# A two-layer mixture of experts around chunked attention: the second layer's first half is routed as two runs of eight row tiles (steps 10 and 12) in place of one of sixteen (step 12)

## The chip, the core and the metric

The kernel runs on one core of a Trainium2 chip. The metric is the device time of one execution in microseconds. Three executions of the kernel before gave 783.9, 779.76 and 784.71 us, median 783.9 us. A fourth execution was recorded by the hardware profiler; it took 776.22 us.

## The reference, cut to what matters

Two sequences ("halves") of 2048 tokens with 128 channels each, all in float32, go through a feed-forward layer, an attention layer and a second feed-forward layer with the same weights.

```python
x = x + 0.5 * ffn(layernorm(x))      # layer 0
x = x + attn(layernorm(x))           # chunked linear attention, 16 heads, chunks of 128 tokens
x = x + 0.5 * ffn(layernorm(x))      # layer 1, the same function

def ffn(x):
    h = x + layer_norm_1(x) @ attn_w.T
    t = layer_norm_2(h)
    top_vals, top_idx = top_k(t @ gate_w.T, 2)      # two of eight experts for each token
    rw = softmax(top_vals)
    # each token's two experts: out += rw * (silu(t @ gate.T) * (t @ up.T)) @ down.T
    return h + out
```

## The kernel before

**Tiles and groups.** A row tile is 128 tokens: 16 in a half, 32 in all. Four row tiles are a group, and groups are numbered through both layers: 0 to 3 and 4 to 7 are the halves in layer 0, 8 to 11 and 12 to 15 the halves in layer 1.

**A layer's front.** For each group the kernel normalizes, projects (`proj`), normalizes again, and forms the logits of the eight experts. Then a *run* of groups is routed (`route_pick`, `route_counts`, `run_totals`, `slot_bases`, `slot_ranks`, `slot_numbers`, `route_shares`, `tile_ends`, `tile_table`): a chain of small VectorE (DVE) operations, most of which wait for the one before, with two matmuls in the middle (`count`, L1588 and L1589) that count the picks of each expert. The result is, for each row and each of its two experts, a slot in a table in memory (`slot_rows`), and a table of expert tiles (`tile_word`). GpSimd (POOL) then scatters the run's rows into their slots, one indirect DMA for each row tile and pick (`scatter`, L586).

**Runs before.** `RUN_GROUPS` has seven: four of two groups in layer 0, and in layer 1 one of four groups (run 4, half 0, sixteen row tiles) and two of two groups (runs 5 and 6, half 1, eight row tiles each). `positions` gives the expert tiles that a run can open: 0 to 31 for run 4, then from 25 on for run 5 and from 41 on for run 6. With runs of eight it gives a layer's runs the tiles from 0, 9, 25 and 41 on.

**Expert tiles.** A layer has 72 expert tiles of 128 slots, worked on in order. SyncE (SP) loads for each its rows (`xs`), its row tags (`back`) and its expert's gate and up weights (`wst`, four buffers); at the first tile of each run it waits until all rows of the run are scattered (`s_scat`) and the run's table is there (`s_table`). From the fifth tile on it also waits until TensorE (PE) is done with the tile four places earlier. PE transposes the rows (L1639), runs the gate and up matmuls (L1651) and the down matmuls (L1666); ScalarE (ACT) does `xsT` and the silu (L753), DVE the product (L1260) and the scaling by the share (L1274, `ys`); POOL scatters the result back (`y_rows`, L602).

**Attention.** Between the layers `attention_steps` runs steps n = -2 to 16, each with one pair of 128-token chunks in its core (0 to 7 are half 0, 8 to 15 half 1). Every engine has the step's work written out in a fixed order. On DVE a step begins with `normalize` (L1357), then the masking of the first chunk's scores (L1394), the head norms, `kv_blocks` (L1404), an update of the state, `group_norm` (L1427), `rw` (L1469), the second chunk's mask, the residual add (L1489), `kw` (L1493) and a second update. The chunk output on PE (L1710) waits for the mask.

**Layer 1's front inside attention.** `FRONT` starts groups 8 to 13 in steps 4, 6, 8, 9, 11 and 13; each takes three steps (`front`, `front_mid`, `front_end`), so the logits of groups 8, 9, 10 and 11 are there in steps 6, 8, 10 and 11. Step 10 holds the middle of group 11 and the end of group 10; step 12 the middle of group 12 alone. `ROUTE` says in which step a run is routed: before, run 4 in step 12. In that step DVE does both picks just before the second mask, the copy of the counts after it, and all that follows at the step's end (L1438 on); PE counts before its second chunk output (L1795); ACT takes an Exp of the gap between the two logits (`top_exp`, L706).

**After attention.** In step 16 PE begins layer 1's first expert tile (`tile(1, -1, ...)`, a transpose that waits for the load of `xs`). POOL's order there is: `scatter(4)`, then `rows_and_backs(1, (5, 6))`, which puts the scatter of the next run after 3 results and that of the last after 20. Run 5 is routed in expert steps 1 to 8 (`route_parts(5, 1)`), groups 14 and 15 are normalized and routed in steps 6 to 28.

Of the kernel before, what the change touches and what calls it, by code (L numbers as in the profile page):

```python
# [11 lines left out]
P = 128  # L12
# [3 lines left out]
T = SEQ // P  # L16
GROUP = 4
G = T // GROUP
E = 8
# [43 lines left out]


FRONT = {4: (2, 0), 6: (2, 1), 8: (2, 2), 9: (2, 3), 11: (3, 0), 13: (3, 1)}
ROUTE = {12: 4}

RING = 28


RUN_GROUPS = ((0, 1), (2, 3), (4, 5), (6, 7), (8, 9, 10, 11), (12, 13), (14, 15))
LAYER_RUNS = ((0, 1, 2, 3), (4, 5, 6))
FRONT_RUNS = 2
BACKS = ((10, 22), (3, 20))
LATE = RUN_GROUPS[-1][0] % G
# [30 lines left out]
def pair_parts(g, turn, stats=None):  # L106

    a, b = g, g + 1
    pe = {turn: (("n1_turn", a), ("n1_turn", b)), turn + 2: (("project", a), ("project", b)),
          turn + 7: (("n2_turn", a), ("n2_turn", b)), turn + 9: (("logits", a), ("logits", b)),  # L110
          turn + 11: (("count", run_of(a)),)}
    act = {turn + 1: (("n1_out", a), ("n1_out", b)), turn + 4: (("roots2", a), ("roots2", b)),
           turn + 5: (("n2_rows", a),), turn + 6: (("n2_rows", b),), turn + 8: (("n2_out", a), ("n2_out", b)),
           turn + 11: (("top_exp", run_of(a)),)}
    dve = {turn + 2: (("add_proj", a),), turn + 3: (("add_proj", b),), turn + 4: (("scale", a), ("scale", b)),
           turn + 9: (("logits", a), ("logits", b), ("first_pick", run_of(a))),
           turn + 10: (("second_pick", run_of(a)),), **slot_parts(run_of(a), turn + 11)}
    if stats is not None:
        act[stats + 2] = (("roots", a), ("roots", b))
        act[stats + 4], act[stats + 5] = (("h_out", a),), (("h_out", b),)  # L120
        dve[stats], dve[stats + 1] = (("stats", a),), (("stats", b),)
        dve[stats + 3] = (("apply", a), ("apply", b))
    return pe, act, dve


def route_parts(run, pick):

    pe = {pick + 2: (("count", run),)}
    act = {pick + 2: (("top_exp", run),)}
    dve = {pick: (("first_pick", run),), pick + 1: (("second_pick", run),), **slot_parts(run, pick + 2)}  # L130
    return pe, act, dve
# [8 lines left out]
    return steps_of  # L140


_FRONTS = ((pair_parts(4, 0), pair_parts(6, 12, 5)), (route_parts(5, 1), pair_parts(14, 11, 6)))
PE_PARTS, ACT_PARTS, DVE_PARTS = ([in_steps(*(parts[i] for parts in layer)) for layer in _FRONTS] for i in range(3))


# [65 lines left out]
def macaron(nc, x_in, consts_in, cols_in, rows_in, bonus_in, weights_in, gate_in, wg_in, wu_in, wd_in, out):  # L212
    with ExitStack() as ctx:
        def sb(name, shape, dt=F32):
            return ctx.enter_context(nc.sbuf_tensor(name, shape, dt))
# [60 lines left out]
        share1 = sb("share1", [P, HALVES * T])  # L276
        ids = sb("ids", [P, TOP, HALVES * T], I32)
        back = sb("back", [P, TILES, 2])
        ones_et = {n: sb(f"ones_et{n}", [P, E * n]) for n in (T // 2, T)}
        over = sb("over", [P, E, T])  # L280
        (total, tiles_e, some, some_sum, rest, rest_sum, open_at, later, fresh, row_0, jump_1, jump_2, room, limit_2,
         word, filled, open_e) = (
# [90 lines left out]
        s_logc = sem("logits_copied")  # L373
# [173 lines left out]
        @block.gpsimd  # L547
        def _(pool):
            link = Chain(pool, s_pool)
            tagged = Chain(pool, s_tag)  # L550
            link.step(pool.memset(empty, 0.0))
            link.wait()
            pool.iota(empty[:, :, C + 1].bitcast(I32), [[1, FILL_ROWS]], base=TOP * TOKENS,
                      channel_multiplier=FILL_ROWS).then_inc(s_zero, 1)
            for k in range(TOP):
                link.step(pool.iota(ids[:, k, :], [[P, HALVES * T]], base=k * TOKENS, channel_multiplier=1))
            pool.memset(vz[:], 0.0).then_inc(s_vz, 1)
            link.wait()

            def tag(run, k, part):  # L560

                t0, n = run_tiles(run)
                half, own = own_rows(run)
                a, b = part * n // 2, (part + 1) * n // 2
                words = slice(own.start + a, own.start + b)
                if k:
                    pool.wait_ge(s_first[run][part], 16 * (n // 2))
                    tagged.step(pool.tensor_copy(tag_words(half, 0)[:, words], share1[:, t0 + a:t0 + b]))
                elif run >= 4:
                    for r in (2 * half, 2 * half + 1):  # L570
                        pool.wait_ge(s_scat[r], 16 * run_tiles(r)[1])
                tagged.step(pool.tensor_copy(tag_words(half, 1)[:, words].bitcast(I32), ids[:, k, t0 + a:t0 + b]))  # L572
                tagged.wait()

            def rows(run, i):

                t0, n = run_tiles(run)
                half, own = own_rows(run)
                k, t = i // n, i % n
                if i == 0:  # L580
                    pool.wait_ge(s_filled[run // 4], 16 * FILL)
                    pool.wait_ge(s_slot, run + 1)
                    pool.wait_ge(s_share, run + 1)
                if t % (n // 2) == 0:
                    tag(run, k, t // (n // 2))
                ins = pool.indirect_dma_start(  # L586
                    slot_rows[run // 4], bass.IndirectOffsetOnAxis(slot[:, k, t0 + t:t0 + t + 1], 0),
                    n2r[half][:, own.start + t, :], None)
                ins.then_inc(s_scat[run] if k else s_first[run][t // (n // 2)], 16)

            def scatter(run):
                for i in range(TOP * run_tiles(run)[1]):
                    rows(run, i)

            def scatter_back(layer, n):

                base = layer * TILES
                pool.wait_ge(s_yc, base + n + 1)
                if base + n >= 4:

                    pool.wait_ge(s_back[(base + n) % 4], 16 * ((base + n) // 4))
                pool.indirect_dma_start(  # L602
                    y_rows, bass.IndirectOffsetOnAxis(back[:, n, 1:2].bitcast(I32), 0),
                    ys[:, n % RING, :], None).then_inc(s_back[(base + n) % 4], 16)

            def combine(run, g):

                layer, half = RUNS[run]
                t0 = half * T + g * GROUP
                xg = X[:, t0:t0 + GROUP, :]  # L610
                hg = H[:, t0:t0 + GROUP, :]
                link.step(pool.tensor_scalar(hg, hg, 0.5, None, ALU.mult))
                link.wait()
                link.step(pool.tensor_tensor(xg, xg, hg, ALU.add))
                link.wait()
                pool.wait_ge(s_got[g % 2], 16 * TOP * (run * G // 2 + g // 2 + 1))
                link.step(pool.tensor_tensor(xg, xg, Y[:, g % 2, 0], ALU.add))
                link.wait()
                pool.tensor_tensor(xg, xg, Y[:, g % 2, 1], ALU.add).then_inc(s_comb, 1)

            def rows_and_backs(layer, runs):

                done = 0
                for run, upto in zip(runs, BACKS[layer]):
                    for n in range(done, upto):
                        scatter_back(layer, n)
                    scatter(run)
                    done = upto
                for n in range(done, TILES):
                    scatter_back(layer, n)  # L630

            scatter(0)
            scatter(1)
            rows_and_backs(0, (2, 3))
            for g in range(G):
                combine(1, g)
            scatter(4)
            rows_and_backs(1, (5, 6))


        @block.scalar
        def _(act):
# [155 lines left out]
            def attention():  # L798
                act.wait_ge(s_vz, 1)

                def step(n, p):
# [54 lines left out]
                    if prep:  # L856
# [7 lines left out]
                        act.activation(gT[:, q], bank[6][:, AT:2 * AT], ACT.Silu).then_inc(s_vg, 1)  # L864
                    if n in ROUTE:
                        top_exp(ROUTE[n])
                    if front is not None:
# [40 lines left out]
        def _(dve):  # L908
# [475 lines left out]
            def attention():  # L1384
# [49 lines left out]
                def step(n, p):  # L1434
                    ahead, prep, close = n + 2 < NA, 0 <= n + 1 < NA, 1 <= n
                    core = 0 <= n < NA
                    front, front_mid, front_end = fronts_at(n)
                    run = ROUTE.get(n)  # L1438
                    q = 1 - p
# [69 lines left out]

                attention_steps(step)  # L1510

            for n in (T // 2, T):
                link.step(dve.memset(ones_et[n][:], 1.0))
            link.wait()
            for n in (T // 2, T):
                link.step(dve.memset(by_expert(ones_et[n], n)[:, :, 0:1], 0.0))
            dve.wait_ge(s_small, 16 * 6)
            decays()
# [11 lines left out]
        def _(pe):  # L1530
# [145 lines left out]
            def attention():  # L1676
# [38 lines left out]
                def step(n, p):  # L1715
                    ahead, prep, close = n + 2 < NA, 0 <= n + 1 < NA, 1 <= n
                    core = 0 <= n < NA
                    front, front_mid, front_end = fronts_at(n)
# [72 lines left out]
                    if prep:  # L1791
                        for a in range(AG):
                            mm = pe.transpose(bank[7][:, AT + a * C:AT + (a + 1) * C], kT[:, q, a * P:(a + 1) * P], ident)
                        mm.then_inc(s_kp, 1)
                    if n in ROUTE:  # L1795
                        pe.wait_ge(s_logc, RUN_GROUPS[ROUTE[n]][-1] + 1)
                        if front_mid is not None:
                            pe.wait_ge(s_h, front_mid + 1)
                        count(ROUTE[n], bank[5])
                    if core:  # L1800
# [79 lines left out]
```

## Time and profile before

| what | value |
|---|---|
| profiled execution | 776.22 us |
| its span, first to last instruction | 774.4 us (1.8 us lie around it) |
| median of three other executions | 783.9 us (779.76 to 784.71) |
| PE busy | 656.8 us, 85% of the span |
| DVE busy | 496.8 us, 64% |
| ACT busy | 380.3 us, 49% |
| POOL busy | 299.9 us, 39% |
| mean granted TensorE clock | 0.965 of full speed |

Busy time is an average over stages: layer 0 up to about 315 us, attention from there to about 540 us, layer 1 from there to the end. A row of the timeline shows the start, the duration from the first to the last instruction merged into it, engine, line, operation, output and input, the count, and in brackets how long the engine had been idle before and what ended that idle time. Operations that do not depend on each other overlap a little, so the distance of two starts says more about cost than one duration.

### The profile page before, as it was taken

How to read it: one execution, taken by the hardware profiler on the slowest of the kernel's cores; microseconds unless marked ns; L12 is line 12 of the kernel's file. 1: busy time of each engine (PE TensorE's matmuls, PEld its weight loads, DVE VectorE, ACT ScalarE, POOL GpSimd, SP SyncE). 2: the span in 40 equal slices, each digit the busy share in tenths (PEclk: the TensorE clock that was granted, in tenths of full speed). 3: DMA queues.
4: the chain of work that ended last, by engine and by line, in shares of the span. 5: the costliest groups of instructions: out<-in, count | busy, mean ns of one | idle time of the engine just before them, and what ended most of it. 6: DMA issues, size and time to landing. Idle time of an engine off the chain costs nothing.

```text
span 774.4 us, 19574 instructions
## 1 busy us (share of the span) xinstructions
PE 656.8 (85%) x5996; PEld 601.2 (78%) x5997; DVE 496.8 (64%) x1607; ACT 380.3 (49%) x798; POOL 299.9 (39%) x339
## 2 busy tenths in 40 slices
PE   0533999999999997999898797496889999999992
PEld 0522999999999996677676676374889999999992
DVE  3677667575333784788889878976486483333474
ACT  3554485643333434565757665263455653333330
POOL 1034661767753434800000000276137627753331
PEclk9999999999999999999999899599799999999996
DMA  9922866768887893100000000011668768887895
GB/s 307 381 104 69 251 190 209 227 202 256 260 256 239 250 317 97 56 2 1 3 2 1 2 2 1 12 52 49 198 205 263 233 208 255 264 255 240 281 322 171
DMA packets 120677, 129.51 MB, mean 167 GB/s; under 512 B 33552, under 2 KB 76688, under 8 KB 120464
## 3 DMA queue, kind: packets, MB, share of 16 engines
q1 hardware_dynamic: 99408, 103.62, 44.4%
q0 software_dynamic: 8704, 17.97, 6.4%
q10 hardware_dynamic: 12480, 6.87, 3.0%
q8 instruction: 43, 0.70, 0.4%
q14 instruction: 42, 0.34, 0.1%
HBM read 98.77 MB, written 29.64 MB: 166 GB/s over the span
## 4 chain that ended last, share of the span: by engine, by line
issue 30%; PE 16%; POOL 8%; DMA 2%; DVE 1%; SPq 0%; POOLq 0%; ACTq 0%; DVEq 0%
PE score_banks L1651 8%; PE bank L1666 5%; POOL slot_rows L586 4%; POOL y_rows L602 4%; PE bank L1651 2%; DMA Y<-y_rows 1%; PE score_banks L1639 1%; DMA y_rows<-ys,back 0%; DMA slot_rows<-n,slot 0%; DMA back<-slot_rows 0%; DVE bn L921 0%; PE bank L1565 0%; PE bank L1579 0%; DVE shared L1260 0%; DVE ys L1274 0%
## 5 line engine op out<-in xcount | busy, mean ns | idle before, releaser
L1651 PE MATMUL score_banks<-xsT,wst 128*128 128x128 f32 x1728 | 219.6, 278 | 0.0
L1651 PEld LDWEIGHTS score_banks<-xsT,wst 128*128 128x128 f32 x1728 | 208.0, 195 | 0.0
L602 POOL DMA_INDIRECT y_rows<-ys,back x144 | 143.0, 993 | 151.4 <-DVE ys L1274 127.2
L1666 PE MATMUL bank<-wd,shared 128*128 x1152 | 152.8, 276 | 5.5 <-DVE ys L1274 5.5
L746 ACT ACTIVATE xsT<-score_banks,cols 128x128 f32<-128x128 f32 x144 | 65.7, 456 | 185.3 <-PE score_banks L1639 182.6
L1666 PEld LDWEIGHTS bank<-wd,shared 128*128 128x128 f32 x1152 | 140.2, 192 | 6.6 <-issue 6.6
L586 POOL DMA_INDIRECT slot_rows<-n,slot x128 | 124.5, 973 | 40.5 <-issue 30.5
L753 ACT ACTIVATE shared<-score_banks 128x512 f32<-128x512 f32 x144 | 85.9, 596 | 54.1 <-PE score_banks L1651 54.0
L572 POOL COPY n<-ids 128x4 int32<-128x4 int32 (+1 forms) x28 | 5.6, 200 | 267.3 <-DVE slot L1154 196.8
L1260 DVE TENSOR_TENSOR shared<-shared,bank 128x512 f32<-128x512 f32 x72 | 49.4, 687 | 70.6 <-PE bank L1651 61.2
L1260 DVE TENSOR_TENSOR shared<-shared,score_banks 128x512 f32<-128x512 f32 x72 | 49.3, 685 | 65.6 <-PE score_banks L1651 50.0
L1394 DVE TENSOR_TENSOR shared<-score_banks,wm 128x1024 f32<-128x1024 f32 x64 | 75.2, 1216 | 6.7 <-PE score_banks L1687 6.7
L1651 PE MATMUL bank<-xsT,wst 128*128 128x128 f32 x576 | 76.1, 275 | 0.0
L1274 DVE TENSOR_SCALAR ys<-bank,back 128x128 f32<-128x128 f32 (+1 forms) x144 | 50.2, 349 | 31.3 <-PE bank L1666 21.2
L1651 PEld LDWEIGHTS bank<-xsT,wst 128*128 128x128 f32 x576 | 70.1, 192 | 0.0
L1639 PE MATMUL score_banks<-consts,xs 128*128 128x128 f32 x144 | 40.4, 281 | 15.6 <-DMA back<-slot_rows 15.4
L1710 PE MATMUL bank<-shared,vz 128*32 128x128 f32 x1024 | 35.7, 281 | 9.3 <-DVE shared L1394 9.3
L1710 PEld LDWEIGHTS bank<-shared,vz 128*32 128x32 f32 x1024 | 26.8, 112 | 14.6 <-DVE shared L1394 12.1
L1687 PE MATMUL score_banks<-rx,kT 32*128 32x512 f32 x256 | 37.4, 655 | 0.0
L1639 PEld LDWEIGHTS score_banks<-consts,xs 128*128 128x128 f32 x144 | 21.2, 147 | 17.7 <-issue 14.8
L690 ACT ACTIVATE n<-H,shift,rstd 128x128 f32<-128x128 f32 x64 | 26.3, 485 | 13.7 <-DVE shift L976 13.7
L677 ACT ACTIVATE H<-X,shift,rstd 128x128 f32<-128x128 f32 x64 | 26.3, 482 | 13.2 <-DVE n L945 13.1
(199 smaller groups left out, 943.4 us busy)
## 6 DMA issues: line engine op xcount, KB each, us to landing
wst<-in_wg SPq DMA_DIRECT2D x144, 256.0 KB
wst<-in_wu SPq DMA_DIRECT2D x144, 256.0 KB
slot_rows<-Y SPq DMA_DIRECT2D x18, 520.0 KB, 9.4
xs<-slot_rows SPq DMA_DIRECT2D x144, 64.0 KB
Y<-y_rows ACTq DMA_DIRECT2D x22, 256.0 KB, 5.4
Y<-y_rows SPq DMA_DIRECT2D x10, 256.0 KB, 3.4
back<-slot_rows SPq DMA_DIRECT2D x144, 1.0 KB
y_rows<-ys,back POOLq DMA_INDIRECT x144
```

Source lines behind the costliest of these rows:

```text
L586: ins = pool.indirect_dma_start(slot_rows[run // 4], bass.IndirectOffsetOnAxis(slot[:, k, t0 + t:t0 + t + 1], 0), n2r[half][:, own.start + ...
L602: pool.indirect_dma_start(y_rows, bass.IndirectOffsetOnAxis(back[:, n, 1:2].bitcast(I32), 0), ys[:, n % RING, :], None).then_inc(s_back[(b ...
L746: act.activation(xsT[:, 1 - k2, :], bank[0][:, 0:P], ACT.Identity, bias=col("ln2_b"), scale=col("ln2_g")).then_inc(s_xT, 1)
L753: act.activation(sg[:, k2, :], bank[1 + k2][:], ACT.Silu).then_inc(s_sg, 1)
L1260: dve.tensor_tensor(hidT[:, k2, :], sg[:, k2, :], bank[3 + k2][:], ALU.mult).then_inc(s_hid, 1)
L1274: dve.tensor_scalar(ys[:, bass.ds(turn(n - 1, near - 1), 1), :], bank[5][:, 0:C], back[:, bass.ds(n - 1, 1), 0], None, ALU.mult).then_inc( ...
L1394: dve.tensor_tensor(att[:, c, own, :], score_banks[:, h * 1024:(h + 1) * 1024].rearrange("p (h i) -> p h i", i=P), wm[:, own, :], ALU.mult ...
L1639: pe.transpose(bank[0][:, 0:P], xs[:, k4, :], ident).then_inc(s_xp, 1)
L1651: mm = pe.matmul(bank[1 + 2 * m + k2][:, c * P:(c + 1) * P], wst[:, w4, m, c * P:(c + 1) * P], xsT[:, k2, :], start=True, stop=True)
L1666: mm = pe.matmul(bank[5][:, 0:C], hidT[:, 1 - k2, c * P:(c + 1) * P], wd[:, bass.ds(at + c * P, C)], start=(c == 0), stop=(c == CH - 1))
L1687: mm = pe.matmul(bank[q][:], kT[own, p, c * P:(c + 1) * P], rx[own, p, c].rearrange("p l i -> p (l i)"), start=True, stop=True)
L1710: mm = pe.matmul(bank[4][32 * q:32 * q + 32, c * P:(c + 1) * P], vz[:, p, c, q, 32 * l:32 * l + 32], att[:, c, q * HQ + l, :], start=False ...
```

## The change

Layer 1 gets four runs of two groups, as layer 0 has. Run 4 is now groups 8 and 9, routed in step 10; run 5 is groups 10 and 11, routed in step 12; the runs of half 1 become 6 and 7. POOL scatters runs 4 and 5 one behind the other ahead of `rows_and_backs`. The vector of ones for sixteen row tiles goes. PE's count waits for the logits of the group that ends in the same step, since both use PSUM bank 5: in step 10 that is group 10, whose logits DVE copies after the second mask; the copy of the counts therefore comes after that too.

```diff
-ROUTE = {12: 4}
+ROUTE = {10: 4, 12: 5}
...
-RUN_GROUPS = ((0, 1), (2, 3), (4, 5), (6, 7), (8, 9, 10, 11), (12, 13), (14, 15))
-LAYER_RUNS = ((0, 1, 2, 3), (4, 5, 6))
+RUN_GROUPS = tuple((2 * r, 2 * r + 1) for r in range(8))
+LAYER_RUNS = ((0, 1, 2, 3), (4, 5, 6, 7))
...
-_FRONTS = ((pair_parts(4, 0), pair_parts(6, 12, 5)), (route_parts(5, 1), pair_parts(14, 11, 6)))
+_FRONTS = ((pair_parts(4, 0), pair_parts(6, 12, 5)), (route_parts(6, 1), pair_parts(14, 11, 6)))
...
-        ones_et = {n: sb(f"ones_et{n}", [P, E * n]) for n in (T // 2, T)}
+        ones_et = {n: sb(f"ones_et{n}", [P, E * n]) for n in (T // 2,)}
...
             scatter(4)
-            rows_and_backs(1, (5, 6))
+            scatter(5)
+            rows_and_backs(1, (6, 7))
...
-            for n in (T // 2, T):
+            for n in (T // 2,):
                 link.step(dve.memset(ones_et[n][:], 1.0))
             link.wait()
-            for n in (T // 2, T):
+            for n in (T // 2,):
                 link.step(dve.memset(by_expert(ones_et[n], n)[:, :, 0:1], 0.0))
...
                     if n in ROUTE:
-                        pe.wait_ge(s_logc, RUN_GROUPS[ROUTE[n]][-1] + 1)
+                        pe.wait_ge(s_logc, RUN_GROUPS[ROUTE[n]][-1] + 1 if front_end is None else front_end + 1)
```

## Rows read from the trace of the kernel before

**Rows 1.** Windows: stretch, length, busy us of each engine (instructions), PEclk, DMA share, GB/s.

```profile
485.50:501.00 15.50, 6.12 (x51) 3.72 (x50) 14.30 (x65) 1.05 (x4) 2.65 (x4) 0.50 0.03 9
...
540.00:551.00 11.00, 5.42 (x27) 5.10 (x28) 0.65 (x2) 3.61 (x7) 0.00 (x0) 0.53 0.54 163
...
586.00:700.00 114.00, 114.00 (x1025) 114.00 (x1024) 55.83 (x168) 52.22 (x98) 67.05 (x77) 1.00 0.81 245
```

**Rows 2.** Timeline of POOL: the first instruction and the last DMA of scatter(4).

```profile
497.23 0.20 POOL L572 COPY n<-ids 128x8 int32<-128x8 int32 x1 [169.54 <-DVE slot L1154]
...
538.30 0.96 POOL L586 DMA_INDIRECT slot_rows<-n,slot  x1 [0.30 <-issue]
```

**Rows 3.** Timeline of PE: attention's last chunk output, then layer 1's first tiles.

```profile
538.18 1.08 PE L1710 MATMUL bank<-shared,vz 128*32 128x128 f32 x32 [1.25 <-DVE shared L1394]
543.68 0.45 PE L1639 MATMUL score_banks<-consts,xs 128*128 128x128 f32 x1 [4.42 <-DMA back<-slot_rows]
...
547.04 0.45 PE L1639 MATMUL score_banks<-consts,xs 128*128 128x128 f32 x1 [0.99 <-DMA back<-slot_rows]
547.28 3.39 PE L1651 MATMUL score_banks<-xsT,wst 128*128 128x128 f32 x16
...
554.30 1.95 PE L1651 MATMUL score_banks<-xsT,wst 128*128 128x128 f32 x16
```

**Rows 4.** Timeline of DVE: the routing of sixteen row tiles in step 12.

```profile
481.11 0.28 DVE L1012 TENSOR_REDUCE best<-L 128x16 f32<-128x128 f32 x1
...
484.95 2.35 DVE L1394 TENSOR_TENSOR shared<-score_banks,wm 128x1024 f32<-128x1024 f32 x2
487.22 0.28 DVE L1034 COPY counts<-bank 128x128 f32<-128x128 f32 x1
...
487.62 0.41 DVE L1489 TENSOR_TENSOR X<-X,bank 128x256 f32<-128x256 f32 x1
...
488.57 0.07 DVE L1055 MEMSET filled<- 128x8 f32 x1
...
500.20 0.62 DVE L1357 TENSOR_SCALAR xn<-X,amv,arstd 128x128 f32<-128x128 f32 x2
```

**Rows 5.** Timeline of DVE: the routing of eight row tiles, runs 0 and 1.

```profile
35.58 0.22 DVE L1012 TENSOR_REDUCE best<-L 128x8 f32<-128x64 f32 x1
...
39.92 0.22 DVE L1034 COPY counts<-bank 128x64 f32<-128x64 f32 x1 [1.21 <-PE bank L1589]
...
49.93 0.20 DVE L938 RECIPROCAL rstd<-root 128x8 f32<-128x8 f32 x1
...
67.62 0.22 DVE L1012 TENSOR_REDUCE best<-L 128x8 f32<-128x64 f32 x1
...
72.08 0.22 DVE L1034 COPY counts<-bank 128x64 f32<-128x64 f32 x1 [1.27 <-PE bank L1589]
...
82.26 0.69 DVE L1260 TENSOR_TENSOR shared<-shared,score_banks 128x512 f32<-128x512 f32 x1
```

**Rows 6.** Timeline of DVE: a wait in step 11 and one in step 13.

```profile
457.80 2.35 DVE L1394 TENSOR_TENSOR shared<-score_banks,wm 128x1024 f32<-128x1024 f32 x2 [0.49 <-PE score_banks L1687]
...
508.35 0.42 DVE L1404 TENSOR_TENSOR add<-bank,consts 128x256 f32<-128x256 f32 x1 [1.49 <-PE bank L1772]
```

**Rows 7.** Timeline of ACT: the Exp of step 12, and what follows it.

```profile
484.31 1.28 ACT L706 ACT_TABLE_LOAD   x1
485.60 0.22 ACT L706 ACTIVATE wexp<-gap 128x16 f32<-128x16 f32 x1
489.35 0.38 ACT L811 ACTIVATE sq<-bank 128x256 f32<-128x256 f32 x1 [3.54 <-PE bank L1710]
```

**Rows 8.** Waits of DVE from 456 to 540 us: total, times, longest.

```profile
DVE add L1404 <- PE bank L1772: 5.0, 5, 1.6
DVE shared L1394 <- PE score_banks L1687: 2.6, 3, 1.1
DVE head_rstd L1451 <- ACT yroot L825: 2.4, 4, 1.1
DVE arstd L1381 <- ACT aroot L789: 1.7, 1, 1.7
```

## The prediction

> **What bounds the kernel now.** I read the busy shares first, then windows cut by stage, then the timelines of POOL, PE and DVE around the routing and at the border of attention and layer 1, and last the waits of DVE. PE is busy for 85% of the span, but that share is no answer for the stage that changes. From 586 to 700 us PE is busy in all 114.00 us at full clock: layer 1's steady part is bound by PE [rows 1], and 72 tiles have to pass whatever the run sizes. So what counts is when the first of those tiles can start; what start gains or loses, the end gains or loses.
>
> That start has two conditions. One is attention's own end: the last chunk output runs at 538.18 and is over at 539.26 [rows 3]. The other is run 4's scatter: POOL begins it at 497.23, when DVE has the slots, and its last DMA is issued at 538.30 and over at 539.26 [rows 2]. Both end at the same moment; behind the scatter comes the load of the first tile, so PE waits 4.42 us for it and 0.99 us for the second tile's, and the first gate matmuls start at 547.28, 8.02 us after attention's last output [rows 3]. Around that pause PE has 0.53 of its clock [rows 1], and those first 16 matmuls take 3.39 us where a later tile's take 1.95 [rows 3].
>
> Attention itself, in the steps in question, is bound by DVE. From 485.5 to 501 DVE is busy for 14.30 of 15.50 us and PE for 6.12, at half clock (1.2 GHz) [rows 1]: PE stands still while DVE finishes the routing, since the next step begins with a `normalize` that is queued behind it. So each microsecond of routing on DVE is a microsecond of attention.
>
> **The change part by part.**
>
> *Routing in step 12 before.* Sixteen row tiles: the picks from 481.11 to 484.95 are 3.84 us, the copies of the counts from 487.22 to 487.62 are 0.40, the rest from 488.57 to 500.20 is 11.63 [rows 4]. Together 15.87 us, all in DVE's order.
>
> *Routing of eight row tiles.* Layer 0 does it already. Run 0, which also sets up the layer's tables as run 4 must: picks from 35.58 to 38.71 (39.92 less the idle 1.21) are 3.13, counts and rest from 39.92 to 49.93 are 10.01, together 13.14 us. Run 1, which has run 5's place in its layer and the same tile positions: picks 67.62 to 70.81 are 3.19, the rest 72.08 to 82.26 is 10.18, together 13.37 us [rows 5]. Half the row tiles cost over four fifths of the time, for the chain has about as many dependent operations as before and many of them work on eight experts, not on rows.
>
> *Step 12 after:* 13.37 - 15.87 = -2.50 us. *Step 10 after:* +13.14 us. In step 10 the count comes behind the copy of group 10's logits, so the second mask no longer hides it, as it does in step 12, where 484.95 to 487.22 covers the matmuls [rows 4]. The front's routing shows that gap bare: 1.21 us [rows 5]. I take 1.2, between 0.4 (the two matmuls overlapping PE's other work) and 1.3. Sum on DVE: 13.14 + 1.21 - 2.50 = +11.85 us.
>
> *The steps behind.* Step 11 now starts as step 13 starts today, behind a long routing tail. It loses the wait of 0.49 for the scores, which PE will have ready, and may gain the 1.49 that step 13 shows at L1404, where PE has to work through its projections at half clock first [rows 6]. From -0.5 to +1.5; I take +0.8, nearer to step 13, whose front parts are the same. Step 13's own pause shrinks by 2.5, so its 1.49 may go in part: 0 to -1.5, taken as -0.4. Attention then ends 11.85 + 0.4 = 12.25 us later (bounds 9.05 and 13.45), at about 551.5 in this execution.
>
> *The start of layer 1.* Before, 32 indirect DMAs with their tags took 42.03 us, from 497.23 to 539.26 [rows 2], so 16 take 21. Run 4's slots are ready by 472 (step 11's first mask starts at 457.80 today [rows 6]; plus the 13.14 and 1.21 of step 10), its rows in place by some 496. Run 5's slots come by 500.20 + 11.85 = 512, its rows by some 536. The first tile starts at 551 or later, and run 5 is only needed from tile 9 on. SP, which has nothing else queued, loads four tiles in the middle of attention and waits for PE. So both load waits go: -5.41 us. If PE also keeps its full clock over the border, the first 16 matmuls gain 3.39 - 1.95 = 1.44 [rows 3], and the two transposes before them, 0.45 each, half of that, some 0.45. I take -7.3, between -5.4 (waits alone) and -8.0 (the whole distance to the first gate matmul). What is late next is DVE's and ACT's work of step 16, which is short.
>
> The Trainium skill (TensorE: Matmul & The Clock Gate, "HAM oscillation — how this bites in real kernels") says that a wait long enough lets PE's clock fall to half, so that the work behind the wait starts cold. The trace agrees: 0.50 behind the routing pause, 0.53 behind the load wait [rows 1]. By that rule the change makes two cold restarts in attention of one and takes away the one at the border: +1.5 and -1.4 us here, which is what the steps above hold.
>
> *What costs nothing.* The second Exp and its table load (1.28 + 0.22) come on ACT in step 10 ahead of `sq`; in step 12 ACT still waited 3.54 us behind them for the chunk output [rows 7], and in step 10 that output comes later by the picks; uncovered they would be 1.5 us. The missing memsets lie where DVE waits for its first inputs. Runs 6 and 7 are routed, scattered and placed among the tiles as 5 and 6 were. POOL's later order is the same, so the end of the kernel follows PE as before.
>
> *Sum.* +12.25 - 7.3 = +4.95 us on the profiled 776.22 (span 774.4), which is 781.2. That execution is 7.7 us under the median of the runs shown. I add the difference to the median: 783.9 + 5.0 = 788.9 us. By the bounds it is +9.05 - 8.0 = +1.1 to +13.45 - 5.4 = +8.1, so 785.0 to 792.0 for the forecast alone.
>
> **The rivals.**
>
> *DVE's delay is absorbed (not slower).* From 456 to 540 DVE waits for PE and ACT for 5.0 + 2.6 + 2.4 + 1.7 = 11.7 us [rows 8]. If those engines run ahead while DVE routes in step 10, the waits of the steps behind shrink. Absorbing all gives 12.25 - 11.7 - 7.3 = -6.8 us, 777.1; the sign turns when more than 4.95 of the 11.7 go. For it: PE is done long before DVE in the pause. Against it: most of these waits end with work that DVE itself set off in the same step, and step 13, behind the longest pause of all, has one of 1.49 [rows 6].
>
> *The low clock spreads.* Step 11 takes its full 1.5, step 13 keeps its own, and the first expert tiles still run at half clock, so that only the 5.41 come back: 13.45 - 5.41 = +8.0 us, 791.9. For it: the two stretches of low clock behind pauses [rows 1]. Against it: the pause at the border is gone.
>
> *The start does not come forward.* If something else held the first tile for as long (the load, POOL, SP), nothing would come back: +12.25, 796.2. The margins above, over 50 us for run 4, speak against it.
>
> **How the numbers follow.** Forecast 0.60, absorbed 0.12, low clock 0.22, no earlier start 0.06. A measurement of this kernel can tell about 1%, 7.8 us. Slower by over 1% holds the last rival, over half of the clock rival and a small tail of the forecast: 0.24. Faster by over 1% needs nearly all waits absorbed: 0.04. Within 1%: 0.72. The range goes from 782, which reaches into the absorbed case, to 795, past the clock case; the three runs shown differ by 5 us among themselves, and that lies in it too.
>
> **What would show each step.** After: a route on DVE in step 10 of some 13 us with an idle of about 1.2 before its copy of the counts; one in step 12 of some 13.4; POOL's two scatters of about 21 us each with a pause between them; SP loading four tiles before 505; attention's last chunk output some 12 us later; first gate matmuls 1 to 3 us behind it, with no wait on a load. The prediction is wrong if attention's end moves by under 8 us, if PE still waits at the first tile, or if new waits come between tile 0 and tile 9.

## The result, and the profile after

The changed kernel takes 786.14 us, median of 20 executions (781.11 to 789.8); the kernel before, on the same chips, 781.21 (775.52 to 785.95, 20 executions). The ratio is 1.0064 with a 95% interval of 1.004 to 1.0088: 3 to 7 us slower, some 5 us in the middle. Ratios leave out an execution that lies more than 1.5% above the fastest of the same kernel.

The profiled execution of the changed kernel has a span of 785.1 us, 10.7 more than that of before. Of these, 4.47 arise ahead of step 10, where both kernels do the same work (the profiled execution of the kernel before, 776.22 us, was itself 5.0 us under its median); only the rest is put down to the change. So everything below is measured from the start of step 10. Line numbers behind L638 are one higher than before, and in the experiments higher again by the lines that they add.

Timeline of DVE, the changed kernel: the `normalize` that opens steps 10 to 13, and between them the starts of the two routings' parts and the waits at `kv_blocks` (L1405).

```profile
445.84 0.60 DVE L1358 TENSOR_SCALAR xn<-X,amv,arstd 128x128 f32<-128x128 f32 x2
...
455.44 0.42 DVE L1405 TENSOR_TENSOR add<-bank,consts 128x256 f32<-128x256 f32 x1 [3.74 <-PE bank L1773]
...
457.35 0.21 DVE L1013 TENSOR_REDUCE best<-L 128x8 f32<-128x64 f32 x1
...
460.39 2.35 DVE L1395 TENSOR_TENSOR shared<-score_banks,wm 128x1024 f32<-128x1024 f32 x2
...
464.04 0.22 DVE L1035 COPY counts<-bank 128x64 f32<-128x64 f32 x1 [1.21 <-PE bank L1590]
...
464.31 0.41 DVE L1490 TENSOR_TENSOR X<-X,bank 128x256 f32<-128x256 f32 x1
...
465.27 0.07 DVE L1056 MEMSET filled<- 128x8 f32 x1
...
475.13 0.59 DVE L1358 TENSOR_SCALAR xn<-X,amv,arstd 128x128 f32<-128x128 f32 x2
...
492.66 0.76 DVE L1358 TENSOR_SCALAR xn<-X,amv,arstd 128x128 f32<-128x128 f32 x2
...
500.57 0.42 DVE L1405 TENSOR_TENSOR add<-bank,consts 128x256 f32<-128x256 f32 x1 [2.33 <-PE bank L1773]
...
502.48 0.21 DVE L1013 TENSOR_REDUCE best<-L 128x8 f32<-128x64 f32 x1
...
508.97 0.28 DVE L1070 TENSOR_TENSOR_SCAN cum<-ones_et,counts 128x64 f32<-128x64 f32 x1
...
518.74 0.59 DVE L1358 TENSOR_SCALAR xn<-X,amv,arstd 128x128 f32<-128x128 f32 x2
```

The same instructions in the kernel before (its waits at `kv_blocks` are at L1404; step 13 opens at 500.20 [rows 4]):

```profile
441.37 0.60 DVE L1357 TENSOR_SCALAR xn<-X,amv,arstd 128x128 f32<-128x128 f32 x2
...
450.90 0.42 DVE L1404 TENSOR_TENSOR add<-bank,consts 128x256 f32<-128x256 f32 x1 [3.67 <-PE bank L1772]
...
456.42 0.60 DVE L1357 TENSOR_SCALAR xn<-X,amv,arstd 128x128 f32<-128x128 f32 x2
...
473.06 0.60 DVE L1357 TENSOR_SCALAR xn<-X,amv,arstd 128x128 f32<-128x128 f32 x2
...
479.19 0.42 DVE L1404 TENSOR_TENSOR add<-bank,consts 128x256 f32<-128x256 f32 x1 [0.56 <-PE bank L1772]
```

Routing eight row tiles costs what layer 0 showed: in step 10 the picks take 3.04 us (457.35 to 460.39), the copies 0.27, the rest 9.86, and the idle time before the copies is 1.21, the front's number [rows 5] to the digit. In step 12 the picks take 3.04 (502.48 to 505.52), the copies 0.26 and the rest 9.77 (508.97 to 518.74).

Timeline of PE, the changed kernel: attention's last chunk output and layer 1's first tiles; it answers to [rows 3].

```profile
556.66 1.08 PE L1711 MATMUL bank<-shared,vz 128*32 128x128 f32 x32 [1.24 <-DVE shared L1395]
557.67 0.33 PE L1640 MATMUL score_banks<-consts,xs 128*128 128x128 f32 x1
558.92 0.59 PE L1734 MATMUL bank<-consts,sq 128*128 128x16 f32 x4 [0.91 <-ACT sq L812]
559.36 0.31 PE L1640 MATMUL score_banks<-consts,xs 128*128 128x128 f32 x1
559.50 1.95 PE L1652 MATMUL score_banks<-xsT,wst 128*128 128x128 f32 x16
...
565.08 1.95 PE L1652 MATMUL score_banks<-xsT,wst 128*128 128x128 f32 x16
```

No wait on a load is left: the first transpose follows the chunk output at once, the first gate matmuls start 1.76 us behind its end at 557.74, and they run at full clock, 1.95 us in place of 3.39. SP had loaded four tiles long before (first and last of their issues, and the first of the fifth tile, from SP's timeline), and POOL's two scatters lay at 472.82 to 494.65 and 516.16 to 537.66:

```profile
497.23 0.35 SPq L520 DMA_DIRECT2D xs<-slot_rows  x1
...
507.26 0.39 SPq L526 DMA_DIRECT2D wst<-in_wu  x1
558.23 0.34 SPq L520 DMA_DIRECT2D xs<-slot_rows  x1
```

Set beside each other, with the prediction's terms:

| stretch | before | after | difference | predicted |
|---|---|---|---|---|
| step 10, start to start | 15.05 | 29.29 | +14.24 | +14.35 |
| step 11 | 16.64 | 17.53 | +0.89 | +0.8 |
| step 12 | 27.14 | 26.08 | -1.06 | -2.50 |
| step 13 to the end of the last chunk output | 39.06 | 39.00 | -0.06 | -0.4 |
| attention's end to the third tile's gate matmuls | 15.04 | 7.34 | -7.70 | -7.3 |
| sum | 112.93 | 119.24 | +6.31 | +4.95 |

Behind the third tile 0.4 us come back: up to the transposes of group 14 (585.83 before, 596.23 after) it takes 144.46 us before and 150.39 after, +5.93. From there on both are bound by PE: 115.00 of 115 us busy in the window 596 to 711, as 114.00 of 114 were [rows 1]. The two lines are from PE's timelines, before and after:

```profile
585.83 1.04 PE L1559 MATMUL bank<-consts,n 128*128 128x128 f32 x8
...
596.23 1.04 PE L1560 MATMUL bank<-consts,n 128*128 128x128 f32 x8
```

Windows of the changed kernel: PEclk is the third number from the right.

```profile
463.00:476.00 13.00, 6.62 (x51) 4.31 (x52) 10.77 (x64) 0.75 (x2) 2.32 (x3) 0.50 0.02 5
...
493.00:498.00 5.00, 4.95 (x23) 4.47 (x23) 4.90 (x15) 0.70 (x4) 1.35 (x2) 0.66 0.10 30
507.00:519.00 12.00, 4.92 (x44) 2.80 (x44) 10.94 (x57) 0.93 (x3) 2.04 (x3) 0.50 0.17 54
...
558.00:570.00 12.00, 11.09 (x101) 11.11 (x101) 7.10 (x24) 7.09 (x14) 1.92 (x2) 1.00 0.49 153
596.00:711.00 115.00, 115.00 (x1034) 115.00 (x1033) 56.15 (x168) 52.64 (x100) 67.50 (x77) 1.00 0.79 241
```

Two routings with PE at half clock where there was one, and full clock at the border: as forecast. New is the second line: PE works at half clock at the beginning of step 12 too. In the profile of the kernel before the like stretch of step 12 was at full clock (window of the kernel before):

```profile
473.00:478.00 5.00, 4.77 (x57) 4.26 (x57) 4.89 (x12) 2.26 (x9) 0.00 (x0) 1.00 0.01 3
```

Both follow a pause of PE of about 2.5 us. The kernel before has such a pause at the beginning of step 10 as well, and there PE did fall to half clock: the same four matmuls took 1.00 us in step 10 and 0.59 in step 12 (PE's timeline of the kernel before).

```profile
441.54 1.00 PE L1733 MATMUL bank<-consts,sq 128*128 128x16 f32 x4 [2.44 <-ACT sq L811]
...
473.23 0.59 PE L1733 MATMUL bank<-consts,sq 128*128 128x16 f32 x4 [2.54 <-ACT sq L811]
```

DVE pays for the low clock in step 12 with the wait of 2.33 us at L1405 (500.57 above); before it was 0.56 (479.19). Waits of DVE in steps 11 to 15 of the changed kernel (475 to 558 us: total, times, longest); they answer to [rows 8]:

```profile
DVE add L1405 <- PE bank L1773: 7.9, 5, 2.3
DVE head_rstd L1452 <- ACT yroot L826: 2.9, 4, 1.1
DVE shared L1395 <- PE score_banks L1688: 2.1, 2, 1.1
DVE arstd L1382 <- ACT aroot L790: 1.6, 1, 1.6
```

Together 14.5 us where there were 11.7: the waits did not absorb the longer routing, they grew.

### The profile page after: what moved, and what is told of

The parts are those of the page before. It is cut to its first block and busy times, and to the rows that moved or that the text cites. A ratio compares the mean times of both kernels' runs of the same rounds, so it can differ in the third digit from the quotient of the medians.

```text
span 785.1 us, 19662 instructions
## 1 busy us (share of the span) xinstructions
PE 661.8 (84%) x6000; PEld 604.7 (77%) x6001; DVE 505.2 (64%) x1670; ACT 382.1 (49%) x800; POOL 301.2 (38%) x345
## 5 line engine op out<-in xcount | busy, mean ns | idle before, releaser
L572 POOL COPY n<-ids 128x4 int32<-128x4 int32 x32 | 6.3, 196 | 259.3 <-DVE slot L1155 189.7
```

## The experiments

Times are medians of all executions; ratios are against the kernel before, which ran on the same chip each time. A difference to the changed kernel is taken from the two ratios, and its bounds are an estimate from their two intervals. Every experiment starts from the changed kernel.

**Is the earlier start of layer 1 what comes back?** SP's first load of layer 1 is held until attention's last chunk output.

```diff
                         sp.wait_ge(s_table, run + 1)
+                        if layer and n == 0:
+                            sp.wait_ge(s_av, 2 * NA)
```

> The changed kernel, with SP's first load of layer 1 held back until attention's last chunk output is done. If the earlier start of layer 1 is what gives back half of the added routing, the load wait of PE returns: some 5 us between the last chunk output and the first transpose, half clock behind it, and a time 5 to 7 us over the changed kernel (786.1), so 791 to 793. If the start of layer 1 was never worth anything (hidden by DVE's or ACT's work of step 16 anyway), the time stays at 786.

794.44 us (790.9 to 796.03, 6 executions), ratio 1.0161 (1.0112 to 1.0209): 7.6 us over the changed kernel (3 to 12), where 5 to 7 were expected. A load wait and the half clock behind it are back, though the wait is 3.33 us and not 5 (PE's timeline):

```profile
555.16 1.08 PE L1713 MATMUL bank<-shared,vz 128*32 128x128 f32 x32 [1.25 <-DVE shared L1397]
559.57 0.45 PE L1642 MATMUL score_banks<-consts,xs 128*128 128x128 f32 x1 [3.33 <-DMA back<-slot_rows]
...
563.00 3.62 PE L1654 MATMUL score_banks<-xsT,wst 128*128 128x128 f32 x16
```

From attention's end to the transposes of group 14 it is 45.44 us, against 38.49 in the changed kernel and 46.57 before. So in the profiles all but 1.1 us of the gain at the border is the early load, and the time moves the same way.

**Is DVE's order the path?** The first pick of run 4 is done four more times.

```diff
                     if run is not None:
+                        for _ in range(4 if n == 10 else 0):
+                            route_pick(run, 0)
                         route_pick(run, 0)
```

> The changed kernel, with the first pick of run 4 done five times in place of once in step 10 (the same result). Four more of 1.54 us are 6.2 us on DVE. If DVE's order is the path in these steps, the kernel takes 6 us more, some 792. If later waits of DVE absorb what comes ahead of them, it takes 0 to 2 us more, 786 to 788.

792.3 us (785.74 to 799.01, 6 executions), ratio 1.0114 (1.005 to 1.0178): by the ratios 3.9 us over the changed kernel, with bounds of -1 to 9 that hold both the 6 us of the path and the 0 to 2 of absorption. So the time doesn't decide, but the profile does. Its step 10 lasts 34.37 us (DVE's timeline, the `normalize` of steps 10 and 11):

```profile
445.55 0.60 DVE L1358 TENSOR_SCALAR xn<-X,amv,arstd 128x128 f32<-128x128 f32 x2
...
479.92 0.59 DVE L1358 TENSOR_SCALAR xn<-X,amv,arstd 128x128 f32<-128x128 f32 x2
```

The kernel with the load held back has the same step 10 but for the four picks, waits as long at `kv_blocks` in it (2.33 us in both profiles) and takes 27.89 us: 6.48 us for four picks. The changed kernel's own step 10, 29.29, had a wait of 3.74 there and is no like comparison. Nothing comes back behind: from step 11 to attention's end it takes 82.63 us with the four picks, 82.12 with the load held and 82.61 in the changed kernel. No absorption.

**Does a wait of DVE hide routing that stands ahead of it?** Both picks move ahead of `kv_blocks`.

```diff
+                    if run is not None:
+                        route_pick(run, 0)
+                        route_pick(run, 1)
                     if core:
                         kv_blocks(n)
...
-                    if run is not None:
-                        route_pick(run, 0)
-                        route_pick(run, 1)
                     if core:
                         mask(n, 1)
```

> The changed kernel, with both picks of a run put ahead of DVE's wait for PE in kv_blocks (3.74 us in step 10 and 2.33 in step 12 of the changed kernel's profile) in place of behind it. If that wait is set by PE and ACT, the picks (3.0 us each) hide in it: 3.0 + 2.3 = 5.3 us less, some 781, level with the kernel before. If the wait is set by what DVE itself handed over, the picks only move: 786.

780.44 us (777.62 to 786.65, 12 executions), ratio 1.0004 (0.9968 to 1.0041): 4.7 us under the changed kernel (1 to 8), where 5.3 were expected, and level with the kernel before. The last pick and L1405, in step 10 and in step 12, with no idle time between (DVE's timeline):

```profile
452.51 0.22 DVE L1027 TENSOR_TENSOR both<-pick 128x64 f32<-128x64 f32 x1
452.65 0.42 DVE L1405 TENSOR_TENSOR add<-bank,consts 128x256 f32<-128x256 f32 x1
...
494.73 0.22 DVE L1027 TENSOR_TENSOR both<-pick 128x64 f32<-128x64 f32 x1
494.87 0.42 DVE L1405 TENSOR_TENSOR add<-bank,consts 128x256 f32<-128x256 f32 x1
```

Step 12 shows the hiding by itself. PE begins it at half clock here as in the changed kernel (1.06 us for the first pair of projections), and it takes 23.65 us in place of 26.08: the wait of 2.33 is gone, and of the 3.05 us of picks only the rest is paid. Step 10 shows less than it seems to. It takes 25.02 us in place of 29.29, but in this profile PE ran its beginning at full clock (0.60 us for a pair of projections, 1.06 in the changed kernel), and what L1405 waits for was done at 450.25, some 0.7 us after the picks began at 449.60 (PE's timeline, step 10):

```profile
445.65 0.60 PE L1694 MATMUL bank<-xT,now 128*128 128x256 f32 x2
...
449.64 0.61 PE L1773 MATMUL bank<-consts,yrstd 128*128 128x128 f32 x4
```

So the picks hid some 0.7 us there; the rest of the 4.27 goes with the clock and with a shorter wait for the counts (0.75 us in place of 1.21).

From step 10 to attention's end it takes 105.93 us (before 97.89, changed 111.90), and 38.51 to group 14's transposes: 144.44 in all, 144.46 before. So waits do absorb, but only routing that is placed ahead of them, and no more than their length; the changed kernel has the picks right behind the longest of these waits.

**What does the half clock cost?** PE gets 20 matmuls of no use during the two long pauses.

```diff
+                    if n - 1 in ROUTE:
+                        for _ in range(20):
+                            pe.matmul(bank[5][:, 384:512], ident, ident, start=True, stop=True)
                     if ahead:
                         pe.wait_ge(s_xn, n + 3)
```

> The changed kernel, with 20 matmuls on unused columns of bank 5 put on PE in steps 11 and 13, ahead of its wait for the rows that DVE normalizes behind the routing; their results are not used. They take some 4.5 us at full clock and the pauses are 6.4 and 6.6. If PE's half clock behind the pauses costs time, it goes or shrinks: up to 0.9 us in step 11, 1.8 in step 12, 1.5 in step 13, so 782 to 785. If the clock is off the path, or if the matmuls run at half clock and delay the step, 786 to 790.

786.04 us (781.08 to 790.01, 12 executions), ratio 1.008 (1.0049 to 1.0111): no change that the intervals show. The profile says why this settles little (PE's timeline: the filler in step 13, the first projections behind it, then a chunk output of step 15 and the first gate matmuls):

```profile
510.27 4.71 PE L1739 MATMUL bank<-consts 128*128 128x128 f32 x40
...
518.08 0.60 PE L1694 MATMUL bank<-xT,now 128*128 128x256 f32 x2
...
547.17 1.93 PE L1711 MATMUL bank<-shared,vz 128*32 128x128 f32 x32 [1.65 <-DVE shared L1395]
...
558.59 3.62 PE L1652 MATMUL score_banks<-xsT,wst 128*128 128x128 f32 x16
```

Step 13's projections run at full clock (0.60 us for a pair, 1.06 in the changed kernel), and by the first mask of step 14 it is 1.6 us ahead. In step 11 only the first pair is quicker (0.63 us, then 1.06). But the clock then falls in step 15 and at the first tile, where the changed kernel had full clock, and the gain is gone: 39.16 us from step 13 to attention's end against 39.00. Step 12 began at half clock here too. That the filler caused the later fall is not shown: without any filler, the kernel with early picks waits 2.88 us at L1405 in step 15 (3.02 here, 1.59 in the changed kernel), and the profiles of the three arrangements below, which have none either, show the first gate matmuls at half clock.

What a stretch of half clock costs can be read in step 10, which lies ahead of the filler and is the same work in three kernels. Behind the same pause of 2.44 us PE was at half clock at once in the changed kernel's profile, and only for a later part of the step's beginning in this one and in that with the load held. DVE's wait at `kv_blocks` was 3.74, 2.35 and 2.33 us, and step 10 took 29.29, 27.92 and 27.89. So that difference of clock alone cost 1.4 us on DVE's path.

**Does spreading the rest of the routing pay?** The parts behind the count are taken apart and put ahead of later waits, in three arrangements. All parts keep their order.

```diff
                     if core:
                         mask(n, 0)
+                    if n - 1 in ROUTE:
+                        slot_bases(ROUTE[n - 1])
+                    if n - 2 in ROUTE:
+                        tile_ends(ROUTE[n - 2])
+                        tile_table(ROUTE[n - 2])
...
+                    if run is not None:
+                        route_pick(run, 0)
+                        route_pick(run, 1)
+                    if n - 1 in ROUTE:
+                        slot_ranks(ROUTE[n - 1])
                     if core:
                         kv_blocks(n)
...
                         run_totals(run)
-                        slot_bases(run)
...
-                        tile_table(run)
                     if n in STATS:
...
+                    if n - 1 in ROUTE:
+                        slot_numbers(ROUTE[n - 1])
+                        route_shares(ROUTE[n - 1])
```

> The kernel with early picks, with the rest of each routing taken apart: totals at the end of the step (10, 12), bases ahead of the head norm's wait and ranks ahead of kv_blocks in the next step (11, 13), slot numbers and shares at that step's end, tile ends and table ahead of the head norm's wait in the step behind (12, 14). PE's pauses of 8.9 and 8.8 us go, and with them the half clock behind them; of the 9.8 us of each tail some 4 us hide in DVE's waits. Steps 10 to 12 take some 54 us where the kernel before takes 58.8, steps 13 to 15 some 42 where it takes 39.1, and layer 1's start keeps the 8 us gained: some 10 us under the kernel before, 770 to 774. If the routing's length on DVE alone counts, wherever it stands, it stays level with the early picks, 780.

774.22 us (772.06 to 778.82, 12 executions), ratio 0.9924 (0.9893 to 0.9955): faster than both kernels, 5.9 us under the kernel before by the ratio, though less than the 10 hoped for. Its profile has 135.19 us from step 10 to group 14's transposes (before 144.46). DVE's waits from step 10 to attention's end fell to 5.3 us (all waits; 21.0 in the changed kernel, 17.2 before). The longest three:

```profile
DVE arstd L1382 <- ACT aroot L790: 1.6, 1, 1.6
DVE add L1405 <- PE bank L1777: 1.4, 1, 1.4
DVE shared L1395 <- PE score_banks L1692: 1.1, 1, 1.1
```

Steps 10 to 12 take 53.29 us (before 58.83), step 13 to attention's end 41.79 (39.06). In this profile the first tile ran at half clock again (3.55 us), so 40.11 us lie between attention's end and group 14, 1.6 more than in the changed kernel; it did so in the profiles of the next two arrangements as well (41.56 and 40.23 us).

The same with the picks left behind `kv_blocks`:

> The changed kernel with the tails spread in the same way, but the picks where the changed kernel has them, behind kv_blocks. If waits absorb pieces and the pauses go, the gain of the early picks (5 us) and that of the spread tail add up: 775 to 779. If the two hide in the same waits, it is as fast as the kernel with both.

778.54 us (770.12 to 785.78, 12 executions), ratio 0.9957 (0.9921 to 0.9993): by the ratios the spread tail alone is worth 8.3 us over the changed kernel (5 to 12). With the early picks, worth 4.7 alone, it is 10.9 together, 2.6 more than without them. That is less than a full addition, as if both hid partly in the same waits, but the intervals of the two spread kernels overlap, and the runs do not tell this from a full addition or from none.

The same as the first, with the tile table ahead of `kv_blocks`:

```diff
                     if n - 2 in ROUTE:
                         tile_ends(ROUTE[n - 2])
-                        tile_table(ROUTE[n - 2])
...
                         slot_ranks(ROUTE[n - 1])
+                    if n - 2 in ROUTE:
+                        tile_table(ROUTE[n - 2])
```

> The kernel with all spread, but with the tile table (1.3 us) ahead of kv_blocks in place of the head norm's wait in steps 12 and 14. The head norm's wait is about 1 us and the pieces ahead of it there are 2.6; if each wait absorbs no more than its own length, this takes 0 to 2 us less than the kernel with all spread.

775.98 us (773.48 to 781.25, 12 executions), ratio 0.9955 (0.9921 to 0.999). It was to be 0 to 2 us faster than the kernel with all spread and is 2.4 slower by the ratios; the intervals overlap, so the two are not told apart, and the idea of filling each wait to its length is not confirmed.

## Why the prediction was right, and where its terms were off

The forecast was 5.0 us slower and the runs show 3 to 7. The two large terms, routing paid on DVE and an earlier start of layer 1, came out for the reasons given; step 12's term did not, and that the number came so close is partly luck.

*The routing on DVE.* Layer 0's routing of eight row tiles stood as the price for layer 1's, and it held: 13.17 us in step 10 without the wait (13.14 said), 13.07 in step 12 (13.37 said). That two runs of eight cost 10 us more than one of sixteen is a matter of many small operations: one on 64 columns takes 0.22 us and one on 128 columns 0.28 to 0.29 [rows 4, 5]. The Trainium skill (VectorE: DVE Perf Modes, "The TRN2 errata — SBUF-src ops pay a fixed extra latency per instruction") says the same in general: a fixed cost for each instruction, which small operands pay again and again.

*DVE's order as the path.* The prediction said that each microsecond of routing is one of attention. Step 10 grew by 14.24 us for 14.38 of routing and wait, both profiles having PE at half clock at its beginning and a wait of 3.7 us at `kv_blocks`. Four more picks made it 6.48 us longer in the profile, and the steps behind gave nothing back.

*The start of layer 1.* -7.3 said, -7.70 measured: no load wait, full clock at the border. Holding the load back cost 6.95 of the 8.08 us that the border had gained up to group 14.

*Where a term was off.* Step 12 was to shrink by 2.50 and shrank by 1.06. Its routing is 2.80 shorter (13.07 for 15.87), but the wait at L1405 is 1.77 longer, because PE begins the step at half clock. The prediction had weighed the low clock in steps 11 and 13 alone; step 12 was not among its terms, and so attention's end came 14.0 us later, just outside the bounds of 9.05 to 13.45. That sat in the direction of the low clock rival. In all four profiles with the changed kernel's picks and tails step 12 takes 25.9 to 26.1 us; of the kernel before there is one profile, so it is open whether its full clock in step 12 is the rule. Why the clock falls there is open too: PE's pause at the step's beginning is 2.5 us in both kernels, and the filler in step 11's pause did not prevent it. That such a pause can bring half clock stood in the trace before, at the beginning of step 10 (the matmuls at 441.54, and the wait of 3.67 us at L1404), and the prediction did not weigh it. The 0.50 that it gives as the clock behind the routing pause is of a window that ends with that pause; behind it the projections are at half clock too, 1.06 us for a pair. A smaller miss: step 13's pause on PE shrank from 8.60 to 6.55 us, but its wait at `kv_blocks` did not (1.58 for 1.49), so the -0.4 taken for it did not come.

*The absorption rival* fell: the waits of steps 11 to 15 went from 11.7 to 14.5 us. That fits the reason given against it, that these waits end with work DVE set off in the same step; no run tests this reason by itself. The early picks show the other side: routing that stands ahead of a wait disappears in it, up to the wait's length. The wait of step 10 at `kv_blocks`, 3.7 us in both profiles, is there to be used, but nothing in the change makes use of it.

*How close the number came.* In the profiles attention ended 1.8 us later than forecast, and the start of layer 1 gave back 0.4 more, so up to the third tile they show +6.31 where +4.95 was forecast, and +5.93 up to group 14. The medians differ by 4.9. Single executions of one kernel differ by some 9 us, so a difference of 1 us between one pair of profiles and the medians means nothing; that the forecast of 5.0 lies so close to 4.9 is luck to the same degree. The absolute forecast, 788.9, was built on the median of three executions, which lay 2.7 us over that of twenty; it came out 2.8 over the measured 786.14.

## What to carry to other kernels

A chain of small dependent operations is paid mostly by its length: running it twice on half the input cost 26.24 us here where one run on all of it cost 15.87. Cut it only where something worth more is waiting for the first half, and work out both sides from a place where the kernel already runs the small form. Here 14 us of longer attention bought 8 us of earlier start.

Where an engine that is the bound also waits, the place of a piece of work in its order decides what it costs: ahead of the wait it hides up to the wait's length (2.4 of 3.05 us in step 12), right behind it it is paid in full. The finer runs became a gain, 5.9 us under the kernel before, once their parts were put ahead of the waits. No run spreads the routing of the kernel before in the same way, so it is not shown that the finer runs are needed for this gain.

## What the runs showed of the hardware

Behind one and the same pause the TensorE clock came out in different ways. At the beginning of step 10 PE pauses for 2.44 us ahead of the same instruction in all nine profiles. Behind it PE ran at half clock (1.2 GHz) at once in three of them (the kernel before, granted clock 0.50 from 441 to 447.5 us, the changed kernel and the last arrangement), fell to half after the first matmuls in five, and kept full clock (2.4 GHz) in one (early picks, 1.00 from 443.9 to 448). In the changed kernel's work up to `kv_blocks` that is worth a wait of 3.74 us on DVE at half clock and of 2.3 us with the later fall; at full clock, in the profile with early picks, the same result was ready some 0.7 us after DVE could first have used it. A term for the clock is better given as such a range than as a number.

The Trainium skill (TensorE: Matmul & The Clock Gate, "HAM oscillation — how this bites in real kernels") ties the fall to idle gaps. The runs agree for the long pauses: behind 6.38 and 6.55 us the changed kernel's projections took 1.06 us a pair, and with filler matmuls in the pause of step 13 they took 0.60. For the short pauses the runs do not give one answer, as step 10 shows, and step 12 with full clock in the kernel before and half in the changed kernel.
